# Expert half: another place for the gate products and for two of the expert sums

## The diff under test

On TensorE the first expert sum comes right behind its own batch's spreading instead of behind the second's. The gates of the next block are cut in three: two ahead of the second expert sum's first half, the third behind it, the fourth between the quarters of the third batch's spreading. The fourth batch's first two quarters are spread ahead of the first two similarities; the second half of the second expert sum follows them, and the third expert sum comes behind the last similarity. On VectorE the four gate products stand between the one-hot steps of the third and fourth batch and the weighings.

```diff
@@ TensorE
-            def normed_and_sum(i, more):
+            def next_normed(i, more):
                 if more:
                     turn_normed(i + 1)
-                    yield
-                yield from expert_sum(i, 0)
+                yield
+
+            def next_gate(i, more):
+                if more:
+                    gates(i + 1, (3,))
+                yield
...
                 run(spread(i, 0))
-                between(spread(i, 1), normed_and_sum(i, more))
+                run(expert_sum(i, 0))
+                between(spread(i, 1), next_normed(i, more))
                 if more:
-                    gates(i + 1)
-                between(spread(i, 2), expert_sum(i, 1))
+                    gates(i + 1, (0, 1))
+                second = expert_sum(i, 1)
+                next(second)
+                if more:
+                    gates(i + 1, (2,))
+                between(spread(i, 2), next_gate(i, more))
                 if more:
                     queries(i + 1)
+                third = spread(i, 3)
+                next(third)
+                next(third)
+                if more:
                     alike = similarities(i + 1)
                     next(alike)
                     next(alike)
-                between(spread(i, 3), expert_sum(i, 2))
+                run(second)
+                next(third)
+                next(third)
                 if more:
                     run(alike)
+                run(expert_sum(i, 2))
+                if more:
                     dense_half(i + 1)
                 run(expert_sum(i, 3))
@@ VectorE
-            def gates(i):
-                for c in range(4):
+            def gates(i, cs=range(4)):
+                for c in cs:
...
+            def hots_and_gates(i, t, before):
+                for k, _ in enumerate(one_hots(i, t)):
+                    gates(i + 1, before.get(k + 1, ()))
+                    yield
...
-                between(weigh(i, 1), one_hots(i, 2))
-                if more:
-                    gates(i + 1)
-                between(weigh(i, 2), one_hots(i, 3))
+                between(weigh(i, 1), hots_and_gates(i, 2, {4: (0,), 5: (1,)} if more else {}))
+                hots = hots_and_gates(i, 3, {1: (2,), 3: (3,)} if more else {})
+                next(hots)
+                between(weigh(i, 2), hots)
```

## What the kernel has to compute

```python
q = (hidden_states @ Wq.T).reshape(b, t, 2, HEADS, RDIM // 2)           # HEADS = 4
sim = jnp.einsum('pbthn,hkpn->pbthk', transposed q, keys)               # 128 keys on each side
sx, ix = jax.lax.top_k(sim[0], TOPK)                                    # TOPK = 8
sy, iy = jax.lax.top_k(sim[1], TOPK)
scores, pk = jax.lax.top_k(all 64 sums of sx and sy, TOPK)
indices = jnp.take_along_axis(all_indices, pk, axis=-1)
w = jnp.einsum('btd,bthkd->bthk', hidden_states, down_embed[indices])
w = jax.nn.silu(w) * jax.nn.softmax(scores, axis=-1)
experts_states = jnp.einsum('bthk,bthkd->btd', w, up_embed[indices])
mlp = jax.nn.silu(hidden_states @ Wg.T) * (hidden_states @ Wu.T) @ Wd.T  # INTER = 512
return mlp + experts_states
```

## The kernel as it stood

| what | value |
|---|---|
| time, median of three | 1908.29 us |
| profiled execution, its own time and its span | 1909.96 us, 1908.2 us |
| VectorE (DVE) busy | 1501.9 us, 79% |
| TensorE matmul (PE) busy | 1475.8 us, 77% |
| ScalarE (ACT) busy | 625.2 us, 33% |
| from 1500 to 1600 us: DVE, PE, ACT busy | 88.89, 79.68, 26.56 us |
| the same addition of the attention output in two blocks that follow each other | starts at 1507.97 and 1596.79 us |

### Profiler output for the unedited kernel

One profiled execution on the slowest core, in us unless ns is written; L12 is line 12 of the kernel. 1 busy time (PEld: TensorE's weight loads), 2 busy tenths in 40 slices (PEclk: granted clock), 3 DMA queues, 4 the chain that ended last, 5 costly groups with the idle time before them and its releaser, 6 DMA issues.

```text
span 1908.2 us, 50215 instructions
## 1 busy us (share of the span) xinstructions
PE 1475.8 (77%) x22048; PEld 983.5 (52%) x22048; DVE 1501.9 (79%) x3595; ACT 625.2 (33%) x938; POOL 136.7 (7%) x137
## 2 busy tenths in 40 slices
PE   5675288887877978878788884787879787878776
PEld 4443155555545645545454462465647464655546
DVE  4884488778697788868889606889898989889896
ACT  2002133333543444444454541313131313223230
POOL 1000111111011110110110110000000000000000
PEclk8777567675977687778888766788989898989898
DMA  8369543221232022202122040000000000000000
GB/s 199 75 154 160 121 92 72 65 60 17 66 65 58 11 65 58 61 15 57 33 36 57 25 108 16 1 2 6 2 7 2 7 2 6 7 1 7 1 6 7
DMA packets 131422, 86.15 MB, mean 45 GB/s; under 512 B 100738, under 2 KB 118276, under 8 KB 126724
## 3 DMA queue, kind: packets, MB, share of 16 engines
q1 hardware_dynamic: 131204, 82.95, 19.9%
HBM read 31.54 MB, written 49.28 MB: 42 GB/s over the span
## 4 chain that ended last, share of the span: by engine, by line
DVE 44%; PE 40%; ACT 7%; issue 6%; DMA 1%; POOL 1%; SPq 1%; DVEq 0%; POOLq 0%; ACTq 0%
DVE mraw L1281 10%; DVE tb L1324 7%; DVE zb L1329 7%; PE pb L1049 5%; PE pb L962 3%; PE pb L1074 3%; PE pb L1063 3%; PE pb L941 3%; DVE iv L1383 3%; DVE sv L1376 2%; PE pb L974 2%; ACT et L638 2%; PE pb L904 2%; DVE r L1459 2%; PE pb L887 2%
## 5 line engine op out<-in xcount | busy, mean ns | idle before, releaser
L1281 DVE TENSOR_REDUCE mraw<-pb 128x2 f32<-128x1024 f32 (+3 forms) x304 | 351.5, 1163 | 117.2 <-PE pb L892 83.0
L638 ACT ACTIVATE et<-pb 128x1024 f32<-128x1024 f32 x224 | 229.1, 1023 | 150.9 <-PE pb L904 149.7
L1324 DVE TENSOR_TENSOR tb<-cst,zb 128x31 f32<-128x31 f32 (+15 forms) x496 | 192.5, 388 | 56.4 <-POOL cst L555 43.6
L1329 DVE TENSOR_TENSOR zb<-zb,tb 128x31 f32<-128x31 f32 (+15 forms) x496 | 179.3, 361 | 13.7
L887 PE MATMUL pb<-kall,qa 64*128 64x512 bf16 (+3 forms) x768 | 140.2, 404 | 56.6 <-DVE mraw L1281 55.1
L1063 PE MATMUL pb<-r,hoty 128*128 128x64 bf16 x3072 | 126.8, 209 | 68.9 <-DVE r L1459 56.9
L941 PE MATMUL pb<-et,a_all 128*9 128x128 f32 x3584 | 174.4, 323 | 1.2 <-ACT rts L651 0.5
L904 PE MATMUL pb<-qm,kall 64*128 64x128 bf16 x2304 | 136.0, 249 | 38.8 <-ACT ed L638 17.0
L1063 PEld LDWEIGHTS pb<-r,hoty 128*128 128x128 bf16 x3072 | 120.7, 109 | 80.3 <-DVE r L1459 59.1
L1049 PE MATMUL pb<-h2T,down_s 128*128 128x512 f32 x256 | 133.3, 675 | 33.6 <-ACT su L722 33.6
L904 PEld LDWEIGHTS pb<-qm,kall 64*128 64x128 bf16 x2304 | 81.4, 106 | 101.6 <-ACT et L638 35.1
(11 more groups left out here) (193 smaller groups left out, 2226.4 us busy)
## 6 DMA issues: line engine op xcount, KB each, us to landing
ed_d<-ed SPq DMA_DIRECT2D x32, 1024.0 KB, 4.5
cst<-ed_d SPq DMA_DIRECT2D x128, 64.0 KB, 4.9
qs_d<-qkp SPq DMA_DIRECT2D x48, 128.0 KB, 2.4
ks_d<-qkp SPq DMA_DIRECT2D x48, 128.0 KB, 2.4
qa<-qs_d SPq DMA_DIRECT2D x64, 96.0 KB, 2.6
kall<-ks_d SPq DMA_DIRECT2D x8, 672.0 KB, 22.8
xin<-L_attn_hidden_states SPq DMA_DIRECT2D x4, 512.0 KB, 9.4
kall<-onesk SPq DMA_DIRECT2D x2, 1024.0 KB, 18.9
```

Of the source, the lines that this page charges most:

```text
L638: nc.scalar.activation(dst, src, ACT.Exp, scale=SCALE).then_inc(s["exp_done"], 1)
L1281: V.reduce_max(mraw[:, bb, :, g0:g0 + count, c0 // 512], unit_bank(k)[:, :].rearrange("p (e n) -> p e n", e=2)[:, :, 0:count * w].rearrang ...
L1324: V.tensor_tensor(tb[:, 0:u, 0:w], xb[:, par, j:j + 1, u:].broadcast_to([P, u, w]), zb[:, par, 0:u, j:j + 1].broadcast_to([P, u, w]), ALU. ...
L1329: V.tensor_tensor(zb[:, par, 0:u, u:], zb[:, par, 0:u, u:], tb[:, 0:u, 0:w], ALU.add).then_inc(s["dve"], 1)
```

## Timing with the edit

New time over old: 1.0103, so slower.

The changed kernel takes 1925.18 us (median of 10 runs) against 1907.3 us: a ratio of 1.0103, 95% interval 1.0074 to 1.0132. It is slower, where 1895 us was forecast.

The account below looks back on a forecast made before the run. VectorE and TensorE were taken to set the end in turns. VectorE's gain of about 4.4 us per block was mostly lost behind TensorE's wait, leaving about 2 us in seven blocks, 14 us: 1895 us, range 1878 to 1911.

Parts of the forecast that it names:

- the gate products lose their wait: VectorE, four gate products: placed behind one-hot work, when their SiLU has long ended, they lose 3.4 us of idle time.
- the third sum has moved onto the path: TensorE: the third expert sum, as long as the first (3.82 us), moves behind the wait for the fourth similarity, delaying the gates.
- the wait for the index spreading goes: TensorE, ahead of the expert gates: the index spreading is by then over, so the 1.57 us before them go.
- the gates start only some 0.8 us earlier: TensorE, expert gates: with the third sum behind the wait for the fourth similarity, they gain only some 0.8 us.
- the second batch's key indices about 4.4 us earlier: VectorE: should reach these indices about 4.4 us earlier in each block, from the gate products' and fourth batch's shorter waits.
- The idle time at the fourth batch: VectorE, before the fourth batch's first weighing: 2 us instead of 3.1, as that batch is spread ahead of the similarities.
- The rival: TensorE's clock halves under the first sum and again after the longer fourth-similarity wait: 1918 us; slower by over 1% 0.11.
- the first sum's place: TensorE: the 3.82 us sum moves into idle 3.6 + 2.3 us before the second batch's spreading; at half clock it delays that batch.

## Afterwards

### Why the prediction was wrong

The forecast was 1895 us, a gain of 13 us (range 1878 to 1911); the kernel lost 18 us.

**The main cause.** The third expert sum was moved behind the fourth similarity, where TensorE has first to wait for VectorE's key indices, and where the dense half, the fourth sum and the expert gates of the next block stand behind it. That alone makes the kernel before as slow as the whole change (1926.3 us against 1925.18), and the change with this sum alone put back takes 1891.63 us, 0.9% under the kernel before. In a block the place costs 6.2 us (91.8 against 85.6), about half for the sum on the path and about half because the granted clock falls to 0.50 in TensorE's idle wait, now 3.74 us long. With the wait filled by matmuls that repeat the dense half, the fourth similarity took 1.16 us instead of 2.08 and the sum 3.84 instead of 5.88, the block went from 91.8 to 88.7 us, and the kernel took 1911.1 us.

**Right: the gate products lose their wait.** They were to come behind one-hot work, when ScalarE's SiLU has long ended. VectorE's 3.4 us of waiting before them are gone in each of the seven blocks that prepare a next one.

**Right in kind: the third sum has moved onto the path, and the wait for the index spreading goes.** The prediction counted the whole sum there, at the length it has at full clock, and gave back the 1.57 us of TensorE's wait for that spreading among the expert gates. Both happened, but the sum ran longer.

**Wrong: "the gates start only some 0.8 us earlier".** These are the expert gates, which TensorE begins once the third sum, the dense half and the fourth sum are done. They start 4.8 us later, counted from the addition of the attention output (1569.85 - 1504.73 = 65.1 us against 1568.26 - 1507.97 = 60.3). This one term turned 2 us of gain in a block into 3 us of loss, and it was mis-sized in two places:

- VectorE was to reach the second batch's key indices about 4.4 us earlier (3.4 for the gate products and 1.1 for a shorter wait at the fourth batch, which add up to 4.5). By the start of the fourth similarity, which waits for these indices, it was 1.7 us (1554.97 - 1504.73 = 50.2 us against 1559.92 - 1507.97 = 52.0). The first sum in its new place ran 5.23 us instead of 3.82, and VectorE waited 1.06 us for the second batch's spreading behind it; the forecast had put nothing there. The idle time at the fourth batch, put at 2 us, was 2.74 + 1.22 us, as the queries took 5.41 us instead of 3.70; with the third sum put back they took 3.80, and VectorE's wait was 1.12 + 1.23 us. Both the sum and the queries were long because the granted clock was 0.50 when they began.
- Behind the indices, some 3.6 us (4.4 - 0.8) were allowed for the moved sum. TensorE took 14.9 us instead of 8.3 from the fourth similarity to the gates, 6.5 us more before rounding: the sum, and another 3 us from half clock (0.92 in the similarity, 2.04 in the sum).

**The rival was named, but thought unlikely.** The prediction described both drops of the clock, under the first sum and behind the wait for the fourth similarity, as its strongest way to the other side. It put that case at 1918 us, without showing the sum, 7 us too low, and gave slower by over 1% a chance of 0.11. It gave no reason for leaving the drops out of its sum. The trace before could be read either way: 3.07 us of idle time at this very place had left the clock at 1.00, but ahead of the second batch it had fallen after 3.6 us. The longer wait of 3.74 us did not leave the clock up. As the forecast had this wait grow, the drop needed a price in the sum itself.

**Not the cause of the loss: the first sum's place.** With it alone put back behind the second batch's spreading the kernel took 1926.14 us, no better, as the gate products then waited for 3.0 us again. With only the third sum put back, the first one still ran at half clock (6.59 us) and the kernel was faster than before. Its new place gives and takes: it frees the gate products and makes VectorE wait for the second batch's spreading, 1.06 us in the changed kernel and 2.42 us with the third sum put back.

**Left open.** From the last addition of the attention output to the end the changed kernel takes 4.5 us longer (138.4 against 133.9 us), and the version with the third sum put back still 3.9 (137.8). The last block has no next one to prepare. In both traces it takes 53.0 us from its first spreading to the end, against 47.1 before. VectorE's waits for the spreading come to 11.6 us there instead of 7.6, and TensorE ends with 64 matmul records of expert sums in a row, 7.39 us, where it ended with 48 in 5.60. So the old order looks better for that block alone; no run tried it.

### What to carry to other kernels

Before work is moved behind a wait, ask how long the engine will then stand idle, and what its clock does: here the sum, moved from ahead of TensorE's wait for VectorE to behind it, cost about 3 us on the path in each block, and the idle engine's clock about another 3. Work that nobody waits for belongs ahead of the wait or in it, and what the next stage hangs on comes right behind it; the rest of this change was worth 0.9% once the third sum stood ahead of the wait again. When a forecast lengthens an idle stretch of TensorE, price the matmuls behind it at half clock from the rows of the same kernel.

### What the runs showed of the hardware

The clock did not need one long pause to fall. In the changed kernel it stood at 0.50 under the queries although the longest pause shortly ahead of them was 1.05 us; TensorE had been busy for 1.75 of 3.60 us:

```profile
1533.90:1537.50 3.60, 1.75 (x49) 1.49 (x47) 3.60 (x5) 0.60 (x1) 0.00 (x0) 0.99 0.00 0
1537.50:1540.00 2.50, 2.45 (x3) 1.17 (x4) 2.50 (x4) 0.34 (x1) 0.00 (x0) 0.50 0.00 0
```

In the version with the third sum put back the same pauses, 1.04 and 0.86 us, stood ahead of the same queries, and these took 3.80 us, at full speed; the granted clock was 1.00 throughout, and TensorE had been busy for 1.79 of 3.60 us. So pauses of this size cost the clock in one order of the work and not in the other, and what decided is open. Nor has one wait one price: with the first sum put back the fourth similarity and the third sum followed the same idle time of 3.74 us, and they took 1.74 and 4.85 us instead of 2.08 and 5.88.
